# Dividing the edge multiplies of a graph attention between ScalarE and VectorE

**Trace summary.** How to read it: one execution, slowest core, us unless ns; L and a number is a source line. 1 busy time by engine, 2 the same in 40 slices (tenths; PEclk the granted TensorE clock), 3 DMA queues, 4 the chain that set the end, 5 groups by cost and what they waited for, 6 DMA issues and landing times. The chain is left out here.

```text
span 3482.8 us, 36539 instructions
## 1 busy us (share of the span) xinstructions
PE 1601.0 (46%) x6090; PEld 579.4 (17%) x6090; DVE 2711.6 (78%) x4517; ACT 1878.0 (54%) x7322; POOL 1478.9 (42%) x1219
## 2 busy tenths in 40 slices
PE   1788888867738699742222222222222222222200
PEld 0111111234425355320000000000000000000000
DVE  5999999641113454117999999999999999999977
ACT  2888888300001111107776777777677777767720
POOL 3000000037663000027666667666766666666502
PEclk8655555768757899865555555555555555555555
DMA  0000000013324544201111211111121111112112
GB/s 15 0 0 0 0 0 0 2 42 87 85 83 121 174 143 143 80 18 39 57 56 57 71 66 57 60 57 57 57 74 63 59 59 57 56 57 76 55 50 82
DMA packets 115859, 201.47 MB, mean 58 GB/s; under 512 B 54423, under 2 KB 75816, under 8 KB 109936
## 3 DMA queue, kind: packets, MB, share of 16 engines
q1 hardware_dynamic: 77856, 170.52, 13.9%
q0 software_dynamic: 37968, 30.56, 5.0%
HBM read 72.73 MB, written 128.30 MB: 58 GB/s over the span
## 5 line engine op out<-in xcount | busy, mean ns | idle before, releaser
L1442 POOL DMA_INDIRECT hs<-h_table,gix x880 | 1185.5, 1347 | 571.3 <-ACT e L1493 299.9
L1493 ACT ACTIVATE e<-wps,hs 128x32 f32<-128x32 f32 x5632 | 1009.7, 599 | 233.8 <-DVEq L1669 188.4
L1482 PE MATMUL wps<-w_edge,ef 18*128 18x512 f32 x1760 | 459.4, 1135 | 1335.8 <-ACT e L1493 786.7
L356 PE MATMUL acc<-q_hot,lo_hot 128*128 128x400 bf16 x1200 | 471.8, 497 | 130.5 <-DVE q_hot L326 66.1
L1482 PEld LDWEIGHTS wps<-w_edge,ef 18*128 18x128 f32 x1760 | 114.0, 306 | 1679.8 <-ACT e L1493 765.5
L310 ACT ACTIVATE lo_hot<-lane,loT 128x128 bf16<-128x128 f32 x1200 | 353.7, 386 | 19.1 <-PE acc L356 18.9
L335 DVE TENSOR_TENSOR edges<-acc,edges 128x400 f32 x600 | 338.5, 564 | 22.5 <-PE acc L356 17.4
L326 DVE TENSOR_SCALAR q_hot<-qcol,qT 128x400 bf16<-128x400 bf16 x1200 | 325.8, 313 | 5.2 <-issue 4.1
L1530 DVE TENSOR_TENSOR e<-wps,hs 128x2048 f32<-128x2048 f32 (+1 forms) x176 | 304.9, 1753 | 19.3 <-DVE rows L1604 12.8
L1504 ACT ACTIVATE e<-e 128x1024 f32<-128x1024 f32 x220 | 234.1, 1067 | 123.1 <-DVE e L1571 114.4
L496 POOL IOTA q_laneI<- 128x256 int32 x1 | 0.3, 341 | 669.5 <-ACTq L493 669.5
(11 more groups left out here) (300 smaller groups left out, 1917.2 us busy)
## 6 DMA issues: line engine op xcount, KB each, us to landing
rows<-rows SPq DMA_DIRECT2D x44, 1920.0 KB
edges_order<-got SPq DMA_DIRECT2D x56, 256.0 KB, 2.6
got_order<-edges_order SPq DMA_DIRECT2D x56, 256.0 KB, 2.9
ef_order<-efT SPq DMA_DIRECT2D x56, 256.0 KB, 3.0
hs<-h_table,gix POOLq DMA_INDIRECT x880
ef<-ef_order SPq DMA_DIRECT2D x44, 320.0 KB, 3.0
msg<-m_parts SPq DMA_DIRECT2D x10, 480.0 KB, 4.9
msg_parts<-msg SPq DMA_DIRECT2D x2, 2400.0 KB, 11.6
```

Source lines behind the costliest of these rows:

```text
L356: ins = nc.tensor.matmul(acc[:, k % BANKS, 0:QW], lo_hot[:, k // UNROLL, s, k % UNROLL, :], q_hot[:, k % QRING, s, :], start=(s == 0), sto ...
L1442: nc.gpsimd.indirect_dma_start(out=hs[u][:, s, :], out_offset=None, in_=d["h_table"], in_offset=bass.IndirectOffsetOnAxis(ap=gix[u][:, s:s ...
L1482: nc.tensor.matmul(wps[:, bank(u, s), :], ef[u][k:k + KM, g * P:(g + 1) * P], w[k:k + KM, :], start=True, stop=True).then_inc(a_mult, 1)
L1493: ins = nc.scalar.mul(e[u][:, s, at], wps[:, bank(u, s), at], hs[u][:, s, f:f + 1])
```

**Starting point.**

| | before |
|---|---|
| median of three runs | 3482.4 us (3480.1 to 3484.31) |
| the profiled execution's own time | 3484.56 us |
| its span | 3482.8 us |
| VectorE (DVE) busy in the span | 2711.6 us (78%) |
| ScalarE (ACT) busy in the span | 1878.0 us (54%) |
| DVE busy between 2000 and 3000 us | 981.46 us |
| ACT busy between 2000 and 3000 us | 721.13 us |
| PE clock granted between 2000 and 3000 us | 0.50 of full speed |

**Task.**

```python
def _L3_gnn_ref(feat, efeat, W_msg, b_msg, W_attn, b_attn, src, dst):
    w_m = (efeat @ W_msg + b_msg).reshape(E, in_f, -1)     # E x 16 x 16
    w_a = (efeat @ W_attn + b_attn).reshape(E, in_f, -1)
    h_src = feat[src][:, :, None]
    e1 = w_m * h_src
    e2 = w_a * h_src
    seg_max = jax.ops.segment_max(e2, dst, num_segments=N)
    ex = jnp.exp(e2 - seg_max[dst])
    denom = jax.ops.segment_sum(ex, dst, num_segments=N)
    attn = ex / denom[dst]
    ft = jax.ops.segment_sum(e1 * attn, dst, num_segments=N)
    return ft.sum(axis=1)
```

**Change tried.** ScalarE multiplies all four tiles of step 1 (`EARLY`), VectorE none of it. VectorE then signals three reads of PSUM a block in place of four, and TensorE no longer waits for VectorE's read of step 1 before step 3. The order of the rest stays.

```diff
-    EARLY = range(2 * SLOTS - 2, 2 * SLOTS)
+    EARLY = range(SLOTS, 2 * SLOTS)
     LATE = [*range(3 * SLOTS, 4 * SLOTS), *range(BLK - 2, BLK)]
-    VSTEPS = {0: (0, SLOTS), 1: (SLOTS, EARLY[0]), 2: (2 * SLOTS, 3 * SLOTS), 4: (4 * SLOTS, BLK - 2)}
-    NV, NS = 4, 3
+    VSTEPS = {0: (0, SLOTS), 2: (2 * SLOTS, 3 * SLOTS), 4: (4 * SLOTS, BLK - 2)}
+    NV, NS = 3, 3
...
-                            if s in (2 * SLOTS, 3 * SLOTS, 4 * SLOTS):
-                                pe.wait_ge(a_read_v, i * 2 * NV + (u * NV + NV + s // SLOTS - 1))
+                            if s in (2 * SLOTS, 4 * SLOTS):
+                                pe.wait_ge(a_read_v, i * 2 * NV + (u * NV + NV + s // (2 * SLOTS)))
                             if s == 3 * SLOTS:
                                 pe.wait_ge(a_read_s, i * 2 * NS + (u * NS + NS + 1))
...
-                for g in (0, 1, 2, 4):
+                for g in VSTEPS:
                     multiply(0, 0, g)
...
                 multiply(1, 1, 0)
-                multiply(1, 1, 1)
...
                         multiply(1 - u, b + 1, 0)
-                        multiply(1 - u, b + 1, 1)
```

**Forecast.** The prediction took VectorE to bound the attention's 44 blocks. 43 blocks at 2.9 us (124 us) plus 5.7 us for block 0, added to 3482.4 us, gave about 3613 us, 8 times in 10 between 3588 and 3638 us.

**After the run.** New time over old: 1.0285, so slower.

The changed kernel took 3580.5 us (median) against 3482.2 us for the kernel before, run beside it: 98.4 us more, a ratio of 1.0285 with a 95% interval of 1.0274 to 1.0296.

A forecast was written before the change was run, and what follows sets the result against it.

The forecast's parts named there:

- VectorE bounds the kernel, and the removed multiply lies on its path: Attention over 44 blocks: VectorE runs almost without a gap, about 40.5 us a block; the removed multiply is 1.22 us.
- ScalarE's 8.6 us of idle time can't take the work: ScalarE's 8.56 us rest a block stands ahead of VectorE's signal; the added 5.7 us a block comes after it.
- The weighing starts later, 3.5 us in the turn with a table load and 2.2 us in the other: VectorE's weighing waits for all exponentials, ending near 18.5 us (with load) or 17.2 us after the signal, against 15.0.
- The 64 multiplies: ScalarE's early tiles after VectorE's signal: 64 multiplies take 11.6 us, to 12.9 us after the signal.
- the five exponentials: ScalarE, after the multiplies: five at 1.1 us each and their small first one end near 18.5 us after the signal.
- TensorE's steps 3 and 4 let VectorE's last multiply end inside the same wait: TensorE's third step waits for the longer read; with two 2.09 us groups, VectorE's last multiply ends about 17.4 us after the signal.
- Behind the weighing everything keeps its distance: Rest of each block after VectorE's weighing: distances stay the same, so the delay passes on unchanged.
- The sum: Whole kernel: 43 blocks at 2.9 us is 124 us, plus 5.7 us for block 0: 3482.4 + 130, about 3613 us.
- block 0: First attention block, where ScalarE alone ends the multiplies: 5.7 us more.
- The 1.22 us come off and the time is 3429 us: Other side: ScalarE's early work hides behind VectorE's shifts and subtractions; all 44 blocks gain 1.22 us; chance of faster 0.03.

**Why the kernel became slower, and by less than predicted.**

**The main cause.** ScalarE's two more tiles add 5.74 us of work (64 multiplies took 11.54 us, 32 took 5.80) right behind the signal with which VectorE releases it in every turn, and ahead of the exponentials and of TensorE's last tiles, for which VectorE must wait. So the mean turn grew from 40.58 to 42.81 us. Added to the kernel before, with VectorE's work and all waits left as they were, that alone gave 3585.6 us, 5 us more than the 3580.5 us of the change. VectorE's relief alone, with the two tiles multiplied by nobody, gave 3430.8 us, 49 us less than before. Put together the 49 us vanish, because VectorE then reaches its next dependence earlier and waits there: 3.4 us a turn in the changed kernel, 2.2 us where it kept its multiply.

**"VectorE bounds the kernel, and the removed multiply lies on its path": right.** VectorE was busy for 981 of 1000 us, and the relief alone did shorten the kernel. Its size was put at the mean duration of the instruction, 1.22 us. With the relief alone the mean turn was 39.45 us, 40.58 - 39.45 = 1.13 us less than before: two multiplies one after the other took 3.42 us where the longer one alone takes 2.29, since such instructions overlap a little.

**"ScalarE's 8.6 us of idle time can't take the work": right.** ScalarE still rests 8.5 us a turn in the changed kernel. That time stands ahead of VectorE's signal and the new work behind it. What took up part of the 5.74 us are the waits of the exponentials for VectorE's subtractions: 2.28 us ahead of the last two, and a slower pace of all five. Both are gone. In the turn with the table load the five ended 7.59 us behind the small exponential ahead of them before (2419.99 against 2411.73 + 0.67), and 4.72 us after.

**"The weighing starts later, 3.5 us in the turn with a table load and 2.2 us in the other": right in its mechanism, too large in its size; this is the step that failed.** The weighing starts 18.0 and 16.7 us after ScalarE's release where it was 15.1 in both: 2.9 and 1.7 us late, 2.3 on average and not 2.9. In the turn with the load the forecast had the exponentials end 18.5 us after the release; they ended at 17.86. The 64 multiplies were sized well, 11.6 us forecast and 11.54 measured. The term that was mis-sized is the five exponentials, put at 1.1 us each. Here are VectorE's subtractions, the small exponential and the first three of the five in the kernel before, each of the three read from a narrow window of its own:

```profile
2410.95 3.49 DVE L1571 TENSOR_TENSOR e<-e,rows 128x1024 f32<-128x1024 f32 x3
2411.73 0.67 ACT L1500 ACTIVATE scale<-scale 128x256 f32<-128x256 f32 x1
2412.20 1.14 ACT L1504 ACTIVATE e<-e 128x1024 f32<-128x1024 f32 x1
2413.33 1.06 ACT L1504 ACTIVATE e<-e 128x1024 f32<-128x1024 f32 x1
2414.47 1.06 ACT L1504 ACTIVATE e<-e 128x1024 f32<-128x1024 f32 x1
```

and the small one and the first two of the changed kernel:

```profile
2463.36 0.94 ACT L1500 ACTIVATE scale<-scale 128x256 f32<-128x256 f32 x1
2463.67 1.57 ACT L1504 ACTIVATE e<-e 128x1024 f32<-128x1024 f32 x1
2464.61 1.57 ACT L1504 ACTIVATE e<-e 128x1024 f32<-128x1024 f32 x1
```

Before, they started 1.13 us apart, each about 0.03 us behind its subtraction: 1.1 us was VectorE's pace and not ScalarE's cost. In the changed kernel nothing holds them back, and they start 0.94 us apart. The last ends at 2469.02, 4.72 us behind the end of the small one ahead of them (2463.36 + 0.94 = 2464.30), where 5.5 us had been forecast. The small one ends 0.3 us behind the multiplies, and had been given about 0.1 us. The Trainium skill says in "ScalarE: Activation LUTs", under "What ACT_TABLE_LOAD costs", that back-to-back activations overlap by about 93 ns. The trace agrees: an exponential that waits for its data has a record of 1.06 us, and in a row they start 0.94 us apart, 0.11 us less. The same section's 1283 ns for the table load is this trace's 1283 ns.

**"TensorE's steps 3 and 4 let VectorE's last multiply end inside the same wait": wrong, though it cost little.** The forecast had that multiply end at 17.4 us, ahead of the exponentials at 18.5. Its own terms give more: two whole groups of 2.09 us and a multiply of 1.22 us behind 12.9 us end at 18.3. It ended at 17.96 us, 0.1 us behind the exponentials. The 16 instructions of both steps took 3.80 us against 2.09 us for 8, and the multiply began at their end (2464.05 + 3.80 against 2467.90): VectorE's two tiles were ready no sooner than the whole of step 4, whose four tiles run side by side. The Trainium skill has it in "TensorEngine Tiling (Array Packing)", under "Key Properties": different tiles can run their matmuls in parallel. The trace agrees: 8 instructions of about 1.1 us each fit in 2.09 us.

So VectorE stood behind two chains of equal length. With step 4 made ahead of step 3, so that only the exponentials were left to wait for, the kernel took 3579.1 us; with each group weighed behind its own exponential, so that only TensorE was left, 3581.2 us. With both edits it took 3545.0 us, and the new wait, 2.86 us in a turn with the table load, stands ahead of VectorE's second maxima of a block, which read the tiles that ScalarE multiplies last. ScalarE's whole work from the signal to the end of these tiles is the third limit, 41.9 us a turn against 40.6 before: with VectorE freed of both waits the kernel still lost 61 us.

**"Behind the weighing everything keeps its distance": right.** From the start of the weighing to ScalarE's next release it was 25.5 us in both kernels, 2469.19 to 2494.64 after and 2420.13 to this row before:

```profile
2445.64 5.79 ACT L1493 ACTIVATE e<-wps,hs 128x32 f32<-128x32 f32 x32 [8.59 <-DVEq L1669]
```

**The sum.** The forecast added 43 turns at 2.9 us and 5.7 us for block 0, 130 us. Measured were 2.23 us a turn (42.81 - 40.58), 96 us over 43 turns, which is 29 of the 32 us between the forecast and the measured time. From the first tile to the first signal of a turn the trace shows 8.8 us more; with one turn of 1.7 to 2.9 us in it, block 0 cost about 6 to 7 us, near the forecast. The other 4 to 5 us are the part ahead of the attention: its first tile came at 1538.5 us in the one trace of the kernel before and at 1533.0 to 1536.3 us in the six traces taken after it, none of which changes that part. No run here says how much of it is the spread of single executions.

**"The 1.22 us come off and the time is 3429 us", the other side of the forecast: not this kernel's.** Nearly this came out (3430.8 us), but only where ScalarE's added work was left out.

**What to carry to other kernels.**

Before work is moved to an engine with idle time, look at what ends that idle time: if it is a signal of the engine to be relieved, and the new work stands behind the signal and ahead of what that engine needs next, the work lengthens the round and the idle time stays as it is. Follow every chain that leaves the lengthened work to its end; a profile names only the last wait, and with two chains of equal length the removal of either wins nothing. For the size of such a change take differences of whole stretches from the timeline (32 and 64 instructions, say) and not sums of single durations. And look at what sets the spacing of instructions: if each starts right behind one of another engine, the spacing is that engine's pace, and they may run closer once they stand in a row (here 0.94 us apart in place of 1.13).

**What the runs showed of the hardware.**

The record of a ScalarE instruction is longer where it stands in a row without waits: an exponential's is 1.57 us in the changed kernel and 1.06 us where it waited for its data. Among multiplies it grows along the row. Here are multiplies of the changed kernel at the start and at the end of one row of 64 (durations in ns, least/median/most):

```profile
L1493 ACT ACTIVATE e<-wps,hs x2: 280/284/288, 2409.0 to 2409.2; 128x32 f32<-128x32 f32 x2
...
L1493 ACT ACTIVATE e<-wps,hs x8: 733/764/793, 2418.4 to 2419.6; 128x32 f32<-128x32 f32 x8
```

All 64 took 11.54 us, 0.18 us each. So the mean duration in a group can't be used as a cost. Busy time over count is right for long rows, and too high for short ones: 1.07 us for exponentials that start 0.94 us apart.

GpSimd's gathers, whose instructions the change leaves as they are, took 1.37 us each before and 1.24 us after in the stretch from 2000 to 2900 us. Here is the group of the kernel before:

```profile
L1442 POOL DMA_INDIRECT hs<-h_table,gix x445 | 608.2, 1367 | 292.0 <-ACT e L1493 163.1 <-issue 122.2 <-DVE e L1530 6.7
```

and of the changed kernel:

```profile
L1442 POOL DMA_INDIRECT hs<-h_table,gix x422 | 521.4, 1236 | 380.9 <-issue 256.5 <-ACT e L1493 124.4
```

In both timelines gathers beside the weighing take up to 1.97 us and gathers beside VectorE's multiplies about 0.95 us; in the changed kernel those beside VectorE's new wait take 0.95 us too. Why was not tried. Behind their first blocks nothing waited for them in either kernel.
